# A graph network on one core: first products behind the casts, weight sums on TensorE, edge correction over tiles 8 to 10, third stage ahead of the branch

## The chip, the cores and the metric

One core of a Trainium2 chip. The metric is the device time of one execution in microseconds (us), smaller is better. The engines are TensorE (PE, with its weight loads PEld), VectorE (DVE), ScalarE (ACT), GpSimd (POOL) and SyncE (SP, which only issues transfers). They run beside each other and meet only at semaphores.

## The reference, cut to what matters

```python
def reference(x, adj, rel, Wq, bq, Wk, bk, W, a1, a2, W1, b1, ... W4, b4):   # x [1354, 512], adj [1354, 1354]
    # layer 0: scores only where a pair of rel (10000 edges) meets an edge of adj
    q, k = x[sub] @ Wq.T + bq, x[obj] @ Wk.T + bk                # 8 heads of 64
    scores = zeros.at[:, sub, obj].set(sum(q * k) / 8)           # elsewhere 0, outside adj -inf
    scores[:, i, i] = 1e-7
    x = layernorm(x + mean_over_heads(softmax(scores)) @ x)
    # layer 1: graph attention, 8 heads of 64
    Wh = x @ W;  e = leaky_relu(Wh @ a1 + (Wh @ a2).T, 0.2)
    h = elu(softmax(where(adj > 0, e, -9e15)) @ Wh)
    out = relu(relu(relu(h @ W1.T + b1) @ W2.T + b2) @ W3.T + b3) @ W4.T + b4
    return layernorm(x + out)
```

adj has about 5 ones in a row. In layer 0 nearly every score is zero, so a row's result is the plain sum of its neighbours over its degree, apart from the few rows (at most 128 edges in all) where an edge of rel lies on adj. These rows are computed exactly and put in afterwards: the edge correction.

## The kernel before

The 1354 nodes are 11 tiles of 128 rows (`NT`), the last with 74. The program has three stages.

`front` (the first two stages, one block of five engine programs). Stage one, tile by tile: `mask_code` (L784) makes adj == 1 as bf16, `flip` (L553) transposes it on TensorE, `turn` (L441) copies it to `near0`, `cut_diagonal` (L789) clears the diagonal on VectorE, and `degrees` (L566) counts ones with 11 small products. `mix(t, n)` (L575) is 11 products of 128x512 in bf16; x is split in three bf16 parts (`xpart` 0, 1, 2: hi, mid, lo), so a tile has mix 0, mix 1 and mix 2 into the one bank Y. `keep_y` (L482) copies Y, `residual` (L813 to 818) adds x and takes the statistics, `normalise`, `finish_norm` and `apply` (L454, L828 to 830, L458) make the normalised tile, `turn_x` and `keep_flip` (L585, L463) transpose it, `wh` (L591) multiplies it by `wcat` (W and 16 columns with the sums of W times a1 and a2), and `record` (L488) keeps the 528 numbers of each node as its record. `neighbours` (L795 to 808) lists up to 16 neighbours of a row with top-8 searches, `first_slots` and `slots_of` (L561, L468 to 1057) give them places. The columns of `wcat` come from `weight_sums` (L945, L948) on VectorE.

Stage two is the edge correction. GpSimd fetches adj at the 10000 pairs (79 gathers, L395). Then `meet`, `columns`, `places`, `one_hots`, `pick`, `slot_ends`, `unique_slots` find the up to 128 edges, `rows_of` fetches their rows, `turn_rows`, `queries`, `attend`, `spread_scores`, `top_scores`, `shares`, `own_rows`, `slot_rows` compute them, and the last transposes, products and scatters (L713, L591, L419, L425) put 128 corrected rows and records into DRAM. `make_tables` and what follows it turn the neighbour lists into gather indices (`nbr`, `owner`). A last chain on VectorE and TensorE (`ext8`, `ext`, `mid8`, `cnt3`) finds the largest scores and sets `flags`: 1 if the input is as sparse as this path wants.

`program` then loads the flag into registers of every engine and branches: `layer1_sparse` (stage three) or `dense_all`. Stage three gathers the records of neighbours (64 gathers of 128 rows, L1543), weighs them, sums them with products (L1776), does the four dense layers in pairs of tiles (L1743, L1811), and normalises tiles 0 to 7 at once, then tiles 8 to 10 (`norms`), with two groups of stores.

The order of the work is written by hand: each engine has its own loop over steps s = 0 to 11. On TensorE a step of the front is flip(s+1), first_slots(s), degrees(s), mix(s,0), turn_x(s-1), mix(s,1), mix(s,2), wh(s-1); the parts of the correction stand at s = 4 and 6 to 9. Ahead of the loop stands flip(0) and the turn of the biases, so mix(0,0) waits for flip(1) and for `count_ready`, that is neighbours(0). On VectorE neighbours(0), weight_sums(), neighbours(1) stand ahead of its loop, then a step is residual(s-1), parts of the correction, mask_code(s+2), finish_norm(s-1), cut_diagonal(s+1), neighbours(s+2). On SP each adj tile waits until the keys of the tile two before are made; adj(2), Wq, Wk, adj(3) stand ahead of its loop.

## Time and profile before

| what | value |
|---|---|
| median of 3 runs (lowest to highest) | 448.0 us (447.44 to 449.2) |
| the profiled execution | 447.14 us, span 444.2 us |
| mean granted TensorE clock | 0.885 |
| busy in the span: PE, PEld, DVE | 321.5, 195.1, 271.5 us |
| busy in the span: ACT, POOL | 163.5, 196.8 us |
| HBM read and written | 37.60 and 11.71 MB |

Times in the views are us from the start of the span. A line such as L575 is a line of the kernel above. Busy time is what an engine works; the brackets at the end of a row give how long it sat idle before it and who released it. The granted clock is 1.00 for the full 2.4 GHz of TensorE and 0.50 for 1.2 GHz. The chain of waits that the page prints begins only at 262.9 us, so the front is read from the timeline.

### The profile page before, as it was taken

Reading aid. Unit: us, or ns where it says so; the run is one execution under the profiler, and the core shown is the slowest. Engines: PE = TensorE matmul, PEld = TensorE weight load, DVE = VectorE, ACT = ScalarE, POOL = GpSimd, SP = SyncE. Lnnn points to the kernel's source line nnn. Section 1 sums busy time; section 2 is a strip of 40 time slices with the busy share of each in tenths; the row PEclk is TensorE's granted clock in tenths of the full one; section 3 lists DMA queues with packets and bytes.
Section 4 is the critical chain, followed back from the end, with each engine's and each line's share of the span. In section 5 each row is a group of like instructions: output and inputs, shape, how many; then the busy total and the mean of one; then the engine's idle time right before and its main releaser. Section 6 shows DMA issues by size and latency. Waiting matters only on the chain. (4 is left out here: it accounts for less than half of the span.)

```text
span 444.2 us, 5477 instructions
## 1 busy us (share of the span) xinstructions
PE 321.5 (72%) x1896; PEld 195.1 (44%) x1907; DVE 271.5 (61%) x653; ACT 163.5 (37%) x346; POOL 196.8 (44%) x167
## 2 busy tenths in 40 slices
PE   0118399999799984997966623767889999898840
PEld 0013155566466662454455412323365656564410
DVE  5899955661665849259143614647678786965660
ACT  2743246545755411446422114013234342325200
POOL 3788878877740020000000217888886877000100
PEclk9999689999999977999888755595989999899985
DMA  8926633322321131010133016565666656100131
GB/s 286 215 64 213 221 111 112 131 73 67 133 75 61 72 111 48 24 49 24 49 90 119 12 10 192 157 200 156 177 180 175 170 149 175 46 24 16 60 128 65
DMA packets 27323, 49.32 MB, mean 111 GB/s; under 512 B 10407, under 2 KB 11444, under 8 KB 27290
## 3 DMA queue, kind: packets, MB, share of 16 engines
q1 hardware_dynamic: 17406, 27.11, 18.6%
q0 software_dynamic: 8192, 18.96, 16.0%
q10 hardware_dynamic: 1692, 2.85, 1.9%
q8 instruction: 16, 0.26, 0.3%
q14 instruction: 17, 0.14, 0.1%
HBM read 37.60 MB, written 11.71 MB: 111 GB/s over the span
## 5 line engine op out<-in xcount | busy, mean ns | idle before, releaser
L395 POOL DMA_INDIRECT got<-in_adj,eidx x79 | 92.1, 1166 | 30.0 <-issue 23.6
L1543 POOL DMA_INDIRECT g_G<-node_records,nbr x64 | 89.7, 1402 | 23.0 <-issue 18.8
L1776 PE MATMUL Zg<-g_G,g_slots 128*128 128x512 f32 x128 | 63.0, 645 | 4.3 <-DVE g_G L1663 4.3
L591 PE MATMUL WP<-wcat,xT 128*128 128x264 f32 x176 | 46.1, 420 | 0.7 <-ACT xT L463 0.7
L1776 PEld LDWEIGHTS Zg<-g_G,g_slots 128*128 128x128 f32 x128 | 26.1, 207 | 34.5 <-issue 29.1
L591 PEld LDWEIGHTS WP<-wcat,xT 128*128 128x128 f32 x176 | 36.7, 210 | 9.1 <-ACT xT L463 1.0
L1663 DVE TENSOR_TENSOR g_G<-g_G,g_wgt 128x3072 f32<-128x3072 f32 (+1 forms) x11 | 35.8, 3254 | 0.0
L813 DVE SCALAR_TENSOR_TENSOR nodes<-nodes,scale,ybuf 128x512 f32<-128x512 f32 x11 | 8.2, 749 | 40.6 <-ACT ybuf L482 40.6
L575 PE MATMUL FY<-mlpn,near 128*128 128x512 bf16 x111 | 30.6, 429 | 1.1 <-issue 0.5
L405 POOL DMA_INDIRECT natural<-adj_x_rows,slotidx x1 | 1.0, 997 | 67.5 <-DMA adj_x_rows<-ybuf 67.5
L575 PE MATMUL FY<-xmid,near 128*128 128x512 bf16 x120 | 28.1, 381 | 0.1
L575 PE MATMUL FY<-xlo,near 128*128 128x512 bf16 x121 | 27.9, 379 | 0.0
L1576 ACT ACTIVATE g_o<-MPg,bias 128x256 f32<-128x256 f32 (+1 forms) x25 | 12.2, 496 | 36.3 <-PE MPg L1743 36.1
L1551 POOL TENSOR_TENSOR stat<-stat,g_half 128x8 f32<-128x8 f32 (+1 forms) x2 | 2.5, 1266 | 50.6 <-DVE stat L1689 50.6
L1743 PE MATMUL MPg<-g_encT,w1T 128*128 128x256 f32 (+1 forms) x80 | 21.6, 427 | 0.7 <-ACT g_encT L1583 0.7
L553 PE MATMUL MT<-identb,codet 128*128 128x128 bf16 x121 | 9.8, 237 | 16.5 <-DVE codet L784 16.5
L488 ACT COPY recb<-WP 128x264 f32<-128x264 f32 x11 | 4.2, 379 | 47.1 <-PE WP L591 46.5
L1811 PE MATMUL OPg<-w4T,g_o 128*128 128x512 f32 x44 | 19.9, 597 | 1.2 <-ACT g_o L1576 1.2
L1754 PE MATMUL SBg<-g_wgtb,g_slotsb 128*128 128x8 bf16 x192 | 6.5, 167 | 18.0 <-DVE g_wgtb L1660 18.0
L799 DVE MAX8 cand<-keys 128x8 f32<-128x339 f32 (+3 forms) x44 | 19.3, 500 | 0.4
L575 PEld LDWEIGHTS FY<-mlpn,near 128*128 128x128 bf16 x121 | 12.1, 107 | 15.2 <-issue 6.2
L585 PE MATMUL WP<-ident,nodes 128*128 128x128 f32 x44 | 7.8, 306 | 14.9 <-ACT nodes L458 14.9
(311 smaller groups left out, 602.4 us busy)
## 6 DMA issues: line engine op xcount, KB each, us to landing
adjt<-in_adj SPq DMA_DIRECT2D x10, 677.0 KB
node_records<-recb SPq DMA_DIRECT2D x10, 264.0 KB, 2.7
adj_x_rows<-ybuf ACTq DMA_DIRECT2D x10, 256.0 KB, 2.0
x_rows<-nodes SPq DMA_DIRECT2D x10, 256.0 KB
g_x<-x_rows SPq DMA_DIRECT2D x10, 256.0 KB, 3.1
nodes<-in_x SPq DMA_DIRECT2D x2, 1024.0 KB, 8.2
out<-g_x SPq DMA_DIRECT2D x1, 2048.0 KB
got<-in_adj,eidx POOLq DMA_INDIRECT x79
```

What stands on the lines that cost most here:

```text
L395: nc.gpsimd.indirect_dma_start(out=got[:, e:e + 1], out_offset=None, in_=adj.rearrange("a (b k) -> (a b) k", k=1), in_offset=bass.Indirect ...
L553: last = nc.tensor.transpose(MT[:, j * P:(j + 1) * P], codet[t % 2][:, j * P:(j + 1) * P], identb[:, :])
L575: last = nc.tensor.matmul(Y[:, :], near0[t % 2][:, j, :], xpart[n][:, j, :], start=(j == 0 and n == 0), stop=(j == NT - 1 and n == 2))
L591: last = nc.tensor.matmul(WP[:, half, 0:HR], rows[:, f, :], wcat[:, f, half * HR:(half + 1) * HR], start=(f == 0), stop=(f == FT - 1))
L799: top8 = nc.vector.max(cand[0:rows, 8 * k:8 * k + 8], keys[0:rows, c0:c1])
L813: STT(nodes[:, t, :], nodes[:, t, :], scale[:, t:t + 1], ybuf[t % 2][:, :], ALU.mult, ALU.add).then_inc(u_ready, 1)
L1543: nc.gpsimd.indirect_dma_start(out=G[t % 3][:, c, :], out_offset=None, in_=v["rec_dram"], in_offset=bass.IndirectOffsetOnAxis(ap=nbr[:, t, ...
L1576: nc.scalar.activation(dst, MP[:, m[0] % 2, 0:w], ACT.Relu, bias=bias[:, b:b + 1]).then_inc(mm_used, 1)
L1663: TT(g[:, 0:n], g[:, 0:n], wgt[t % 2][:, 0:n, :].rearrange("p c (h d) -> p c h d", d=1) .to_broadcast([P, n, HEADS, DK]), ALU.mult).then_i ...
L1743: last = nc.tensor.matmul(MP[:, m[0] % 2, 0:w], l, r, start=(n == 0), stop=(n == len(terms) - 1))
L1776: last = nc.tensor.matmul(Z[:, t % 2, :], slots[t % 2][:, c, :], G[t % 3][:, c, 0:D], start=(c == 0), stop=(c == chunks(t) - 1))
L1811: last = nc.tensor.matmul(OP[:, t % 2, :], o3[:, f, j * P:(j + 1) * P], w4T[:, f, :], start=(f == 0), stop=(f == 1))
```

## The change

- TensorE starts mix(0,0) after flip(0): each product waits only for its cast. flip(1) and the turn of W stand between its last products. first_slots(s) moves to the next step, turn_x(s-1), flip(s+1) and wh(s-1) stand behind mix(s,2).
- weight_sums: W is transposed on TensorE, a block-diagonal matrix `ablk` is made of a1 and a2, and 16 small products give the 16 columns; ScalarE copies.
- The mask, the cleared diagonal and the degree are one VectorE instruction; cut_diagonal and the 11 degree products are gone.
- The correction: columns and places at s = 8, one-hots in two parts (three buffers instead of two), picks in two parts and spread keys at 9, rows, queries, scores at 10 and after the loop. Wq and Wk are turned in four parts at s = 3 to 6.
- SP: biases and a1, a2 ahead of W; one adj tile is loaded per step, s+2 in step s.
- Stage three follows the front without a branch; the flag is finished in it and read after it; the dense path runs only if it is 0, and then writes the output anew. Its chain ext8, ext, mid8 stands at the head of stage three. The front's block ends without GpSimd's drain.
- Stage three normalises and stores tiles 8, 9 and 10 one by one.

```diff
@@ program
         front(nc, sem, v)
+        layer1_sparse(nc, sem, v)
         (flag,) = load_flag(nc, flags[0:1, 1:2])
-        with nc.If(flag == 1):
-            layer1_sparse(nc, sparse_sem, v)
-        with nc.Else():
+        with nc.If(flag == 0):
+            nc.all_engine_barrier()
...
             dense_all(nc, dense_sem, v)
@@ front
-        block = ctx.enter_context(nc.Block())
+        block = ctx.enter_context(nc.Block(no_gpsimd_drain=True))
@@ SP
+            for name, c0, k in (("a1", 13, 4), ("a2", 17, 4)):
+                sp.dma_start(brow[c0:c0 + k, :], v[name].rearrange("(c r) d -> c (r d)", r=2)).then_inc(bias_in, 16)
...
-            for t in range(NT):
-                if t + 4 < NT:
-                    load_adj(t + 4)
-                store_x1(t)
-                if t >= 1:
-                    store_record(t - 1)
+            for s in range(1, NT + 1):
+                store_x1(s - 1)
+                if s >= 2:
+                    store_record(s - 2)
+                if s + 2 < NT:
+                    load_adj(s + 2)
@@ ScalarE, in the loop of casts and behind it
+                    if t >= 8:
+                        keep_turned_w(t - 8)
...
+            keep_turned_w(3)
+            turn(1)
+            degrees(0)
...
+            nc.scalar.copy(wcat[:, :, D:], PA[:, 0:FT * 2 * HEADS].rearrange("p (t a) -> p t a", t=FT)
+                           ).then_inc(prods_ready, 1)
             act.wait_ge(numbered, 1)
+            keep_y(0)
@@ TensorE
+            def weight_sums():
+                pe.wait_ge(wt_used, FT)
+                pe.wait_ge(blk_ready, 4)
+                for t in range(FT):
+                    for c in range(FT):
+                        last = nc.tensor.matmul(PA[:, t * 2 * HEADS:(t + 1) * 2 * HEADS], wturned[:, c, t * P:(t + 1) * P],
+                                                ablk[:, c, :], start=(c == 0), stop=(c == FT - 1))
+                last.then_inc(sums_full, 1)
@@ mix(t, n), behind each product
+                    if t == 0 and n == 0 and j >= 7:
+                        if j == 7:
+                            pe.wait_ge(wcat_in, 16 * FT)
+                        if j == 9:
+                            flip(1)
+                        turn_w(j - 7)
@@ TensorE's loop
             flip(0)
+            mix(0, 0)
+            pe.wait_ge(bias_in, 112)
+            nc.tensor.transpose(MI[:, 32:53], brow[:, :], ident[0:21, 0:21]).then_inc(bias_full, 1)
+            mix(0, 1)
+            weight_sums()
+            mix(0, 2)
+            for s in range(1, NT):
+                pe.wait_ge(y_kept, s)
+                first_slots(s - 1)
+                mix(s, 0)
+                if 3 <= s <= 6:
+                    turn_weights(s - 3)
+                if s == 9:
+                    pick(0, 6)
+                if s == 10:
+                    turn_rows()
+                mix(s, 1)
+                if s == 8:
+                    columns()
+                if s == 9:
+                    pick(6, len(EC))
+                if s == 10:
+                    queries()
+                mix(s, 2)
+                if s == 8:
+                    places()
+                if s == 9:
+                    spread_keys()
+                if s == 10:
+                    pe.wait_ge(y_kept, s + 1)
+                    first_slots(s)
+                    spread_scores()
+                turn_x(s - 1)
                 if s + 1 < NT:
                     flip(s + 1)
                 if s == 9:
                     spread_unique()
+                wh(s - 1)
+            turn_x(NT - 1)
+            wh(NT - 1)
+            own_rows()
             make_tables()
@@ VectorE: mask_code
-                TS(codet[t % 2][0:rows, 0:N], adjt[t % 2][0:rows, :], 1.0, None, ALU.is_equal).then_inc(code_ready, 1)
+                STT(codet[t % 2][0:rows, 0:N], adjt[t % 2][0:rows, :], 1.0, offd[0:rows, at:at + N], ALU.is_equal, ALU.mult,
+                    accum_out=degree[0:rows, t:t + 1]).then_inc(code_ready, 1)
@@ VectorE's loop
             neighbours(0)
-            weight_sums()
-            neighbours(1)
...
+            for s in range(1, NT):
+                if s == NT - 1:
+                    unique_slots()
+                residual(s - 1)
+                if s == 1:
+                    finish_norm(s - 1)
+                if s == 9:
+                    place_edges()
+                    one_hots(0, 3)
+                if s == NT - 1:
+                    same_rows()
+                if s + 1 < NT:
+                    mask_code(s + 1)
+                if s > 1:
+                    finish_norm(s - 1)
+                if s == NT - 1:
+                    row_degrees()
+                if s == 9:
+                    one_hots(3, len(EC))
+                neighbours(s)
...
+            attend()
+            residual(NT - 1)
+            finish_norm(NT - 1)
+            top_scores()
+            shares()
+            list_rows()
             slot_rows()
+            fill_tables()
+            lonely()
@@ layer1_sparse
-        norms = ((0, FIRSTNORM), (FIRSTNORM, NT))
+        norms = ((0, FIRSTNORM),) + tuple((t, t + 1) for t in range(FIRSTNORM, NT))
```

## Rows read from the trace of the kernel before

**Rows 1.** Busy time by stretch: PE, PEld, DVE, ACT, POOL; granted clock, DMA share, GB/s
```profile
34.20:53.50 19.30, 10.74 (x63) 5.03 (x62) 18.89 (x38) 6.82 (x13) 15.37 (x13) 0.86 0.70 231
53.50:140.90 87.40, 80.86 (x496) 50.88 (x501) 48.39 (x144) 48.95 (x116) 59.47 (x52) 0.97 0.29 96
140.90:213.90 73.00, 58.66 (x334) 37.18 (x337) 47.16 (x123) 28.12 (x62) 3.00 (x3) 0.89 0.14 51
...
256.30:263.70 7.40, 0.00 (x0) 0.00 (x0) 0.00 (x0) 0.00 (x0) 0.00 (x0) 0.51 0.00 1
...
439.50:444.20 4.70, 0.00 (x0) 0.00 (x0) 0.00 (x0) 0.00 (x0) 0.00 (x0) 0.50 0.04 10
```
**Rows 2.** Timeline, start: start us, busy us, engine, line, operation, [idle before, releaser]
```profile
20.81 0.61 ACT L503 CAST mlpn<-nodes 128x512 bf16<-128x512 f32 x1
...
27.87 0.62 ACT L508 CAST xmid<-rest 128x512 bf16<-128x512 f32 x1 [0.78 <-DVE rest L963]
...
33.37 4.90 DVE L945 TENSOR_TENSOR turned<-wcat,w4T 128x512 f32<-128x512 f32 x8
...
34.24 4.36 PE L575 MATMUL FY<-mlpn,near 128*128 128x512 bf16 x11
```
**Rows 3.** Timeline of TensorE, a regular tile and the start of the next
```profile
81.51 2.32 PE L575 MATMUL FY<-mlpn,near 128*128 128x512 bf16 x10
84.58 0.66 PE L585 MATMUL WP<-ident,nodes 128*128 128x128 f32 x4 [0.74 <-ACT nodes L458]
...
89.82 3.72 PE L591 MATMUL WP<-wcat,xT 128*128 128x264 f32 x16
...
94.19 0.41 PE L566 MATMUL FMI<-onesb,near 128*128 128x1 bf16 x11
94.68 2.32 PE L575 MATMUL FY<-mlpn,near 128*128 128x512 bf16 x10
```
**Rows 4.** Timeline of TensorE, the turn of a tile behind the edge correction
```profile
174.81 1.12 PE L585 MATMUL WP<-ident,nodes 128*128 128x128 f32 x4 [6.60 <-ACT nodes L458]
```
**Rows 5.** Timeline, scores to corrected records
```profile
199.62 0.69 DVE L902 TENSOR_TENSOR d<-FPA,same 128x512 f32<-128x512 f32 x1 [3.18 <-PE FPB L652]
...
211.55 1.62 PE L657 MATMUL FPA<-natural,eqm 128*128 128x512 f32 x2 [3.66 <-DVE natural L924]
...
236.68 1.46 PE L668 MATMUL FMI<-ellb,slotT 128*128 128x18 bf16 x52
...
242.05 0.21 ACT L540 ACTIVATE c<-c 128x1 f32<-128x1 f32 x1
...
243.83 1.12 PE L713 MATMUL FPA<-ident,natural 128*128 128x128 f32 x4 [2.09 <-DVE natural L938]
...
252.97 1.00 POOL L425 DMA_INDIRECT node_records<-natural,slotidx x1 [6.81 <-ACT esd L490]
```
**Rows 6.** The four loads of W (L347): issue times in ns, then issue to landing
```profile
L347 SPq DMA_DIRECT2D wcat<-in_L_gnn_W x4: 596/2658/6140, 6.7 to 18.0; - x4
...
DMA to landing us min/median/max: 4.4/8.9/12.5
```
**Rows 7.** Groups by line and form: busy us, mean ns, idle before
```profile
L463 ACT COPY xT<-WP 128x512 f32<-128x512 f32 x11 | 6.4, 586 | 12.9 <-PE WP L585 12.9
...
L618 PE MATMUL FPB<-halves,hot 128*128 128x6 bf16 x79 | 6.1, 204 | 0.9 <-DVE hot L850 0.9
...
L644 PE MATMUL FPB<-turned,natural 128*128 128x512 f32 x8 | 3.6, 592 | 0.0
```
**Rows 8.** VectorE on the tile of adj: ns min/median/max
```profile
L784 DVE TENSOR_SCALAR codet<-adjt x11: 854/860/910, 11.1 to 172.0; 128x1354 bf16<-128x1354 f32 x10, 74x1354 bf16<-74x1354 f32 x1
L795 DVE SCALAR_TENSOR_TENSOR keys<-adjt,revn x11: 1557/1562/1565, 29.1 to 174.0; 128x1354 f32<-128x1354 f32 x10, 74x1354 f32<-74x1354 f32 x1
```
**Rows 9.** Timeline, the first scores of stage three
```profile
275.55 0.21 DVE L1648 TENSOR_TENSOR g_wgt<-g_G,g_here 128x48 f32<-128x48 f32 x1 [4.80 <-DMA g_G<-node_records,nbr]
```
**Rows 10.** DMA issues: KB each, median us from issue to landing
```profile
natural<-in_L_gnn_Wq SPq DMA_DIRECT2D x1, 1024.0 KB, 7.0
```

More of the change, by code:

```diff
@@ L215, in front @@
         adjt = [sb(f"adjt{k}", [P, N]) for k in range(2)]
-        codet = [sb(f"codet{k}", [P, NP], BF16) for k in range(2)]
+        codes = sb("codes", [P, 2 * NP], BF16)
+        codet = [codes[:, k * NP:(k + 1) * NP] for k in range(2)]
         rest = [sb(f"rest{k}", [P, D]) for k in range(2)]
@@ L224, in front @@
         turned = sb("turned", [P, 2, FT, D])
-        hot = [sb(f"hot{k}", [P, P, CC], BF16) for k in range(2)]
         nums = sb("nums", [P, P, CC], BF16)
@@ L235, in front @@
         column = keys[:, 0:NT * CT * KMAX].rearrange("p (s k) -> p s k", k=KMAX)
-        prods = turned[:, :, :, :]
-        abc = v["w4T"][:, :, :]
+        ablk = sb("ablk", [P, FT, 2 * HEADS])
+        ablkf = ablk[:, :, :].rearrange("p c a -> p (c a)")
+        wturned = turned[:, 0, :, :]
+        w_jobs = [([wcat[:, t, c * P:(c + 1) * P] for t in range(FT)], wturned[:, c, :]) for c in range(FT)]
+        MID = 1280
+        offd = sb("offd", [P, MID + N], BF16)
         same, penal, keq, ub, eqm = (sb(n, [P, P]) for n in ("same", "penal", "keq", "ub", "eqm"))
```

500 lines of the change are left out of this document (241 added, 259 removed).

## Prediction, made before the change was run

> **What bounds the kernel now.** I read the windows by stage first [rows 1], then the timeline of the first tile [rows 2], one regular tile [rows 3], the edge correction [rows 4] and the hand-over to the third stage [rows 5]. The profiled execution has a span of 444.2 us and a time of 447.14 us, so 2.9 us lie around the span; the median of the three runs is 448.0, 0.9 us above it. All sums below are made on the profiled execution.
>
> The reader is to see five stretches. (a) Until 34.2 us TensorE does next to nothing; its first product of a tile starts at 34.24 [rows 2], and tile 1 starts only at 53.5, a stretch in which TensorE is busy 10.74 of 19.30 us [rows 1]. It waits there for VectorE, which runs the weight sums (8 products, 4.90 us, then two reductions) between the neighbours of tile 0 and tile 1 [rows 2]. (b) From 53.5 to 140.9 TensorE is busy 80.86 of 87.40 us: it is the bound, and a regular tile takes 94.68 - 81.51 = 13.17 us [rows 3]. (c) From 140.9 to 213.9 it is busy 58.66 of 73.00 us: the edge correction, packed in tiles 7 to 9, stalls it, worst with 6.60 us ahead of the turn of a tile, where a normalisation stood behind one-hots, slot ends and same rows on VectorE [rows 1, 4]. (d) After the last tile a serial chain of all engines leads to the corrected records, whose store is issued at 252.97 [rows 5]. (e) Nothing at all runs from 256.3 to 263.7 (7.40 us: end of block, flag, branch), and 4.70 us pass at the very end after the last store [rows 1]. The third stage between them is not touched in its loop.
>
> **Start (first products behind the casts, weight sums on TensorE).** Removed ahead of tile 0: the waits for its neighbours and for the cleared diagonal. The first product of row block j can now follow the cast j. The new order puts a wait for all four weight loads ahead of the turn of weights at j = 7. Queued behind it on TensorE are the last three first products and the flip of tile 1; ScalarE then waits for the turned block inside its cast loop, and VectorE for the casts. The four loads are issued between 6.7 and 18.0 us and land 4.4 to 12.5 us later [rows 6]; seven small loads now go ahead of them on SP's queue, each issued in no more than the 0.6 us of the shortest of these four [rows 6], so up to 4 us, an estimate of 2.5. I take the last landing at about 18.0 + 2.5 + 6.5 = 27 us, bounds 25 and 33. The cast of block 7 starts at 20.81, the last one at 27.87 [rows 2], so the casts are held some 5 us and end near 33.4. Then mix 0,1 takes 11 x 0.2 to 0.4 us, the 16 fp32 products of the weight sums (16 columns) have no row: bounded by 16 x 0.25 = 4 and 16 x 0.5 = 8 us, I take 4 (warm TensorE), and mix 0,2 2.4 us. The clock is at its lower level at first: the first eleven products now take 4.36 us, a warm set of ten 2.32 [rows 2, 3]. With the copy of Y (0.6) and one turn of queues, tile 1 starts at 45.6 us instead of 53.5: **-7.9 us**, bounds -14 (weights in time) and -3 (weights late, low clock throughout).
>
> **Regular tiles.** Removed from TensorE per tile: 11 degree products (0.41 us, 0.49 to the next product [rows 3]) and the 0.74 us in which it waits for the normalised tile, since the turn of tile s-1 now stands after mix 2 of tile s. Added: the copy of the turned tile is no longer hidden under mix 1 and 2, because weight products now follow it directly: copy of Y, its store's issue and the copy of the turned block; a copy takes 0.59 [rows 7], so with the issue and the turns of semaphores the weight products start 1.65 us after the last mix product, of which turn and flip fill 1.1 with work. New tile: 3 x 2.37 (mix) + 1.65 + 3.56 (weight products, 3.72 busy [rows 3]) + 0.2 = 12.6 us. VectorE: the mask is no longer a fast tensor_scalar but a scalar_tensor_tensor with a sum; its nearest row is that of the keys, 1.56 us [rows 8], about 0.7 more than the mask takes now. VectorE's step is then about 9.6 us and ScalarE's 8.5, both under 12.6, so this is hidden; without cover it would cost 0.7 a tile. Tile 1 to tile 7: 6 x 12.6 + 4 x 1.0 for the turns of Wq and Wk (now in four parts) = 79.6 against 87.4: **-7.8 us**.
>
> **Edge correction over tiles 8 to 10.** Step 7 is regular. Step 8 holds the columns (0.5 late, met is made after the neighbours). In step 9 the 79 picks cost their 6.1 us [rows 7] and about 1.6 us of waiting: one-hots 3 to 9 stand behind mask and normalisation of tile 9 on VectorE. Step 10 holds the queries, 2 x 3.6 us busy [rows 7], and two turns of rows, 1.0. From the start of tile 7 to the last product of tile 10: 12.6 + 7.7 + 5.5 + 14.9 + 6.5 + 15.2 = 62.4 us; now that is 140.9 to 222.2, 81.3 us: **-18.9 us**. What goes is the 6.60 us stall and its like: the fast path of VectorE is no longer blocked for a whole correction.
>
> **What is given back behind the last tile.** The scores, whose spreading was before tile 9's second mix, now come after all products. Chain: last query, attend (4.4 us from 189.56, where it starts now), residual and normalisation of tile 10 (to +6.5 after the last product), then scores, exponent and shares as now, from 199.62 to 211.55, 11.9 us, less some 0.7 for a table load that is done early [rows 5]; lists 1.2; tables 5.4 as now (236.68 to 242.05 [rows 5]), and 1.6 to the slot rows; then 8.4 us from the turn of the slot rows at 243.83 to the end of the record's copy, 0.8 ahead of the store at 252.97 [rows 5]. The sum is 36 us against 30 now (222.2 to 252.2): **+6 us**. The front then ends at 223.7 instead of 252.2, 28.5 us earlier.
>
> **Hand-over, no branch.** Now the flag needs its chain of maxima and small products behind the record (to 256.3); the new stage needs the store alone, 0.8 + 2.3 us: **-1.0 us**. The chain of maxima (3.2 us) and the turns of the MLP weights now stand at the head of the third stage. They are covered by the first six gathers: VectorE waits 4.80 us for them, until 275.55, 11.9 us into the stage [rows 9], and the shifted chain is ready about 10 us in; if it were not covered it would cost up to 3.2. Four small flag operations behind the first scores: +0.4. The 7.40 us of nothing [rows 1] is block end, flag load and branch. Load and branch don't vanish, they move to the end, where all engines pay them one after the other with the end of the program, 4.70 us now. What goes is the leap over the dense code or the fetch behind it, and GpSimd's drain: bounds 0 and -5, I take -1.5, nearest to the first since only the drain is really taken out. **-1.1 us** together. A row shows the empty 7.40 us, and by it alone taking away the branch would give 5 us or more. The Trainium skill (Runtime: NRT & Kernel Launch, Instruction fetch mechanics) says that a taken branch out of the fetched window waits for a fetch of its target; by that rule the cost only changes place, since the new form leaps over the dense code at the end, and the sum would be 418 instead of 416.5. No row here tells the fetch from the rest.
>
> **Last norms.** Tiles 8, 9 and 10 are each normalised by themselves: two more rounds of four small operations, 0.8 us each, partly beside waits. The last store goes out 0.7 us later, but the 512 KB that now leave just ahead of it are gone by then. **0 us**, bounds -1.5 and +1.
>
> **Sum.** 447.1 - 7.9 - 7.8 - 18.9 + 6 - 1.0 - 1.1 + 0 = 416.4, and with 0.9 for the median 417.3. I forecast **417.5 us**.
>
> **Rivals.** (1) The weight loads take the place of the neighbours as the wait of the first tile: they land at 33 us or later, casts and masks are held, and the start gains nothing. For it: 12.5 us is the longest landing [rows 6], and Wq and Wk now follow at once without the wait of a mask. Against it: the shortest is 4.4 [rows 6]. Time 417.5 + 7.9 = 425. (2) In steps 9 and 10 VectorE becomes the bound: it has one-hots, mask, normalisation, neighbours, unique slots, same rows and attend in a row, and a normalisation that comes late stalls the turn again. Two such stalls of 6 us [rows 4] give 429. For it: VectorE is 47 of 73 us busy in that stretch now; against it: one-hots are cut in two so that the norm goes between. (3) **Slower than before:** the loads of adj. Load s+2 now stands behind two stores and leaves when the keys of tile s are made, at 7.5 us of a step, where now two tiles are fetched ahead; it must be there by 18.7 us (mask, norm and neighbours fit in behind it until then). Landing may take 11.2 us; each us more costs 9 us over the tiles, and from 14.5 us on the kernel is slower than before; at 16 us it takes 460. Against it: 1 MB of Wq lands in 7.0 us [rows 10] while the small gathers run, and these loads have 677 KB. (4) The change doesn't do what it says: the branch costs nothing where it is and more at the end, 421.
>
> **How the numbers follow.** Forecast, within 407 to 423: 0.68. Rivals 1 and 2, 423 to 432: 0.17. Rival 4 beyond its share in the forecast: 0.04. More gain than the bounds, under 407: 0.06. Between 432 and 446: 0.02. Slower (rival 3): 0.03. The range of 8 in 10 is 406 to 429. No measurable change, within 0.5% (about what a measurement of this kernel can tell), is nearly empty: 0.01; faster by more 0.96, slower by more 0.03.
>
> **What would show it.** Tile 1's first product near 45.6 us (start); a period of 12.6 us between tiles 2 and 7, with VectorE's mask near 1.6 us; no stall over 2 us ahead of a turn in tiles 8 to 10; last product of tile 10 near 188 us; record store issued near 224.5; third stage starting 4 to 6 us later; its first scores as far into the stage as now, 11.9 us; more than 4.7 us at the end. The prediction is wrong if the period is VectorE's or a load's, or if the wait at j = 7 reaches past 33 us.

## The result, and the profile after

The changed kernel takes 404.6 us (median of four runs, 403.8 to 407.1) against 448.0 for the kernel before: ratio 0.904, interval 0.899 to 0.909. Forecast were 417.5 us and a range of 406 to 429. The direction held; the gain was 43 us instead of 30, and the time is 1.4 us below the range. Measured twice more as a control, the same kernel gave 408.2 us (405.4 to 409.4) and 408.4 us (404.0 to 410.7). Runs more than 1.5% above the fastest of their kernel are slow ones and are left out wherever kernels are compared below, which leaves 405.4 us for the second control, 444.7 for b_nobranch, 405.1 for e_table and 405.6 for e_warm. The median of the ten runs of this kernel that remain is 406.1 us, which is just inside the forecast range. So the forecast is 11 to 13 us too high, and the time lies at the lower end of the range or up to 1.4 us below it.

The profiled execution of the kernel after took 407.14 us, with a span of 405.3 us, 40.0 us less than the profiled one of before. Its windows by stage answer to [rows 1] (columns as there):

```profile
15.10:41.90 26.80, 20.96 (x94) 11.78 (x97) 18.09 (x34) 15.63 (x34) 21.04 (x19) 0.94 0.58 168
41.90:122.30 80.40, 76.08 (x425) 49.22 (x432) 54.46 (x150) 50.23 (x116) 64.56 (x53) 1.00 0.34 112
122.30:188.20 65.90, 61.33 (x338) 37.71 (x342) 45.05 (x125) 28.20 (x71) 13.20 (x13) 0.92 0.23 80
188.20:227.20 39.00, 25.64 (x200) 17.50 (x200) 25.52 (x63) 13.96 (x30) 2.56 (x2) 0.74 0.19 61
227.20:230.90 3.70, 0.00 (x0) 0.00 (x0) 0.00 (x0) 0.00 (x0) 0.99 (x1) 1.00 0.05 18
...
400.60:405.30 4.70, 0.00 (x0) 0.00 (x0) 0.00 (x0) 0.00 (x0) 0.00 (x0) 0.50 0.03 9
```

The reader is to see that TensorE is busy in 76.1 of 80.4 us over tiles 1 to 6 and in 61.3 of 65.9 us over tiles 7 to 10; that the chain behind the last tile runs at a mean clock of 0.74; and that only 3.7 us, with a scatter of 1 us in them, lie between the record's copy and stage three, where 11.6 stood before (7.4 of them empty), while the 4.7 us at the very end have stayed.

Cut at the same marks in both traces, the 40 us are:

| stretch | before | after | change | forecast |
|---|---|---|---|---|
| start of span to tile 1's first product | 53.5 | 41.9 | -11.6 | -7.9 |
| tile 1 to tile 7 | 87.4 | 80.4 | -7.0 | -7.8 |
| tile 7 to the last product of tile 10 | 81.3 | 65.9 | -15.4 | -18.9 |
| last product to the end of the record's copy | 30.0 | 39.0 | +9.0 | +6 |
| copy to the first instruction of stage three | 11.6 | 3.8 | -7.8 | -2.1, with all below |
| stage three, to the issue of its last store | 169.0 | 164.8 | -4.2 | +0.4, in the -2.1 |
| last store to the end of the span | 11.5 | 9.6 | -1.9 | 0 |
| outside the span | 2.9 | 1.8 | -1.1 | in the -2.1 |

Timeline of TensorE at the start (answers to [rows 2]; start us, busy us, engine, line, operation, idle before):

```profile
21.72 0.61 PE L632 MATMUL FY<-mlpn,near 128*128 128x512 bf16 x1 [0.79 <-ACT mlpn L520]
22.12 1.07 PE L605 MATMUL FPA<-ident,wcat 128*128 128x128 f32 x4
...
33.11 3.72 PE L613 MATMUL FPA<-ablk,turned 128*128 128x16 f32 x32 [0.29 <-ACT ablk L536]
...
41.87 2.53 PE L632 MATMUL FY<-mlpn,near 128*128 128x512 bf16 x11
```

The turn of W (L605) follows the product of its block without idle time: W was there by 22.1, not at 27. Casts, not W, pace the first products. The eleven traces with this start, unchanged, have tile 1 at 40.3 to 43.5 us. A regular tile (answers to [rows 3]) and the mask (to [rows 8]):

```profile
55.04 2.32 PE L632 MATMUL FY<-mlpn,near 128*128 128x512 bf16 x10
...
61.94 0.60 PE L648 MATMUL WP<-ident,nodes 128*128 128x128 f32 x4
...
63.77 3.83 PE L654 MATMUL WP<-wcat,xT 128*128 128x264 f32 x16 [0.61 <-ACT xT L471]
...
67.79 1.46 PE L632 MATMUL FY<-mlpn,near 128*128 128x512 bf16 x6
```
```profile
L840 DVE SCALAR_TENSOR_TENSOR codes<-adjt,offd x11: 1558/1560/1569, 10.6 to 149.2; 128x1354 bf16<-128x1354 f32 x10, 74x1354 bf16<-74x1354 f32 x1
```

The period is 12.75 us (13.62 in steps 3 to 6, with the turns of Wq and Wk), its only idle time the 0.6 us for the copy of the turned block, and the mask takes 1.56 us. Step 9 with the picks (answers to [rows 4]) and the chain behind the last tile (to [rows 5]), all engines:

```profile
153.12 1.25 PE L681 MATMUL FPB<-halves,d 128*128 128x6 bf16 x16
154.62 4.47 PE L632 MATMUL FY<-xmid,near 128*128 128x512 bf16 x10 [0.24 <-issue]
...
165.55 0.70 PE L687 MATMUL FPA<-d,ones 128*128 128x256 f32 x2 [2.18 <-DVE d L918]
166.08 0.62 PE L648 MATMUL WP<-ident,nodes 128*128 128x128 f32 x4
```
```profile
190.32 2.01 PE L716 MATMUL FPA<-d,ones 128*128 128x512 f32 x2 [1.12 <-DVE d L955]
...
196.27 0.68 DVE L964 TENSOR_TENSOR d<-FPA,same 128x512 f32<-128x512 f32 x1
...
207.33 1.96 PE L721 MATMUL FPA<-natural,eqm 128*128 128x512 f32 x2 [2.35 <-DVE natural L986]
...
210.00 1.55 PE L732 MATMUL FMI<-ellb,slotT 128*128 128x18 bf16 x52 [0.71 <-DVE ellb L1009]
...
215.74 1.28 ACT L580 ACT_TABLE_LOAD   x1
217.03 0.20 ACT L580 ACTIVATE c<-c 128x1 f32<-128x1 f32 x1
217.27 0.16 DVE L998 RECIPROCAL c<-c 128x1 f32<-128x1 f32 x1 [5.59 <-ACT c L580]
218.82 1.12 PE L782 MATMUL FPA<-ident,natural 128*128 128x128 f32 x4 [3.50 <-DVE natural L1000]
...
220.61 5.76 PE L654 MATMUL WP<-wcat,natural 128*128 128x264 f32 x16 [0.68 <-ACT natural L582]
...
226.95 0.19 ACT L498 COPY esd<-WP 128x16 f32<-128x16 f32 x1
227.94 0.99 POOL L433 DMA_INDIRECT node_records<-natural,slotidx  x1 [6.80 <-ACT esd L498]
230.94 0.24 POOL L1578 IOTA g_rows<- 128x128 f32 x1 [2.00 <-POOLq L209]
```

The turn behind the picks waits no longer for its tile (it stood 6.60 us in [rows 4]); a wait of 2.18 us for VectorE, in the edge correction's L687, is left just ahead of it. The ten products of mix 1 take 4.47 us instead of 2.3 to 2.5, at a granted clock of 0.50 behind the picks. The 16 weight products of the corrected rows take 5.76 us, as they did before the change, where the same 16 take 3.83 in a regular tile. A table load of ScalarE (1.28 us) lies on the chain, and VectorE and TensorE wait for what stands behind it.

### The profile page after: what moved, and what is told of

It reads as the page before. It is cut to its first block and busy times, and to the rows that moved or that the text cites. A ratio compares the mean times of both kernels' runs of the same rounds, so it can differ in the third digit from the quotient of the medians.

```text
span 405.3 us, 5349 instructions
## 1 busy us (share of the span) xinstructions
PE 321.5 (79%) x1821; PEld 194.1 (48%) x1834; DVE 271.8 (67%) x655; ACT 164.9 (41%) x355; POOL 203.4 (50%) x169
## 5 line engine op out<-in xcount | busy, mean ns | idle before, releaser
L403 POOL DMA_INDIRECT got<-in_adj,eidx x79 | 97.0, 1228 | 30.9 <-issue 23.8
L654 PE MATMUL WP<-wcat,xT 128*128 128x264 f32 x176 | 42.9, 398 | 6.0 <-ACT xT L471 6.0
L654 PEld LDWEIGHTS WP<-wcat,xT 128*128 128x128 f32 x176 | 33.2, 194 | 13.2 <-ACT xT L471 7.9
L1592 POOL TENSOR_TENSOR stat<-stat,g_half 128x1 f32<-128x1 f32 (+1 forms) x4 | 3.3, 825 | 48.7 <-DVE stat L1730 48.7
L490 ACT COPY ybuf<-FY 128x512 f32<-128x512 f32 x11 | 6.4, 585 | 35.9 <-PE FY L632 35.9
L1810 PE MATMUL MPg<-g_encT,w1T 128*128 128x256 f32 (+1 forms) x80 | 19.9, 402 | 0.7 <-ACT g_encT L1624 0.7
L593 PE MATMUL MT<-identb,codes 128*128 128x128 bf16 x121 | 10.3, 244 | 12.4 <-DVE codes L840 12.4
L632 PEld LDWEIGHTS FY<-xlo,near 128*128 128x128 bf16 x121 | 12.2, 103 | 15.1 <-issue 2.9
L466 ACT ACTIVATE nodes<-nodes,stat 128x512 f32<-128x512 f32 x11 | 8.9, 813 | 25.1 <-DVE stat L882 25.1
L632 PEld LDWEIGHTS FY<-xmid,near 128*128 128x128 bf16 x121 | 12.2, 102 | 14.2 <-issue 2.5
```

What stands on the lines that cost most here:

```text
L403: nc.gpsimd.indirect_dma_start(out=got[:, e:e + 1], out_offset=None, in_=adj.rearrange("a (b k) -> (a b) k", k=1), in_offset=bass.Indirect ...
L466: nc.scalar.activation(nodes[:, t, :], nodes[:, t, :], ACT.Identity, scale=stat[:, 3, t:t + 1], bias=stat[:, 2, t:t + 1]).then_inc(normed, 1)
L593: last = nc.tensor.transpose(MT[:, j * P:(j + 1) * P], codet[t % 2][:, j * P:(j + 1) * P], identb[:, :])
L632: last = nc.tensor.matmul(Y[:, :], near0[t % 2][:, j, :], xpart[n][:, j, :], start=(j == 0 and n == 0), stop=(j == NT - 1 and n == 2))
L654: last = nc.tensor.matmul(WP[:, half, 0:HR], rows[:, f, :], wcat[:, f, half * HR:(half + 1) * HR], start=(f == 0), stop=(f == FT - 1))
L1810: last = nc.tensor.matmul(MP[:, m[0] % 2, 0:w], l, r, start=(n == 0), stop=(n == len(terms) - 1))
```

## Experiments on the hand-over

The theory: the 7.4 us of nothing were GpSimd's drain, which stands behind its own scatter of records. Rivals: the branch, or the load of the flag.

**a_drain.** The kernel after, with the drain back.

```diff
-        block = ctx.enter_context(nc.Block(no_gpsimd_drain=True))
+        block = ctx.enter_context(nc.Block())
```

> The changed kernel with GpSimd's drain put back at the end of the front's block; nothing else. In the kernel before, 11.55 us pass from the end of the last record copy to the first instruction of stage three, in the changed one 3.8 us. Theory D (the drain behind the indirect transfers is the empty time): the stage starts 4 to 6 us later, 409 to 411 us. Theory B (load of the flag and the branch are the empty time): 0 to +0.5 us, about 405. My recorded theory had under 1.5 us for it.

416.4 us (ratio to before 0.930, interval 0.925 to 0.935). The first instruction of stage three, on GpSimd:

```profile
225.77 1.00 POOL L433 DMA_INDIRECT node_records<-natural,slotidx  x1 [7.41 <-ACT esd L498]
235.92 0.24 POOL L1578 IOTA g_rows<- 128x128 f32 x1 [9.15 <-POOLq L209]
```

From the end of the record's copy (224.96) it is 10.96 us against 3.80: the drain costs 7.16 us. The rest of the 9 to 12 us by which the median rose is not in the gap. What the drain spends its time on is not shown. It is not the scatter's landing, which comes 2.3 us after its issue, at 228.1, 7.8 us ahead of stage three (from 226 to 236 us: issue, times, us to landing):

```profile
node_records<-natural,slotidx POOLq DMA_INDIRECT x1, 2.3
```

**b_nodrain.** The kernel before, with that line changed the other way.

```diff
-        block = ctx.enter_context(nc.Block())
+        block = ctx.enter_context(nc.Block(no_gpsimd_drain=True))
```

> The kernel before with the drain at the end of the front's block taken out; branch left where it is. Theory D: 4 to 6 us faster than before, 442 to 444. Theory B: within 0.5 us of before, 448.

440.6 us (0.983, 0.979 to 0.987).

```profile
253.77 0.19 ACT L490 COPY esd<-WP 128x16 f32<-128x16 f32 x1
...
259.02 0.24 POOL L1537 IOTA g_rows<- 128x128 f32 x1 [3.25 <-POOLq L204]
```

The gap is 5.06 us instead of 11.55: one line is worth 6.5 us, with branch and flag load in place.

**b_nobranch.** The kernel before, third stage ahead of the flag as in the change, drain kept.

```diff
+        layer1_sparse(nc, sem, v)
         (flag,) = load_flag(nc, flags[0:1, 1:2])
-        with nc.If(flag == 1):
-            layer1_sparse(nc, sparse_sem, v)
-        with nc.Else():
+        with nc.If(flag == 0):
```

> The kernel before with only the order of stages changed: stage three follows the front without a branch, the flag (still made in the front, with its chain) is read after it, the dense path runs only if it is 0; drain kept. Theory B (the branch costs where it stood and hardly anything at the end): 4 to 6 us faster, 442 to 444. Theory D: within 1 us of before. Recorded theory (load and branch only change place): 446.5 to 448, with 4.7 us at the end growing to 10.

445.2 us, 444.7 without the slowest (0.989, 0.983 to 0.995). The gap is 10.95 us, 0.6 less than before. Outside the span lie 1.6 to 1.9 us in its four runs; with the branch ahead of stage three it was 2.7 to 4.7 in the runs of before and 2.5 to 4.4 in those of b_nodrain. The medians of before are 4.2 and, in the call of b_both, 3.7, against 1.7 here and 1.8 in b_both: the branch is worth 1.9 to 2.6 us there.

**a_load.** The kernel after, with one more flag load at the boundary, of a cell that is filled early.

```diff
         front(nc, sem, v)
+        load_flag(nc, flags[0:1, 0:1])
         layer1_sparse(nc, sem, v)
```

> The changed kernel with one more load of a flag value into the registers of all engines between the front and stage three, without a branch on it. If the load is a large part of the empty 7.4 us: +2 to +5 us, 407 to 410. If the branch itself or the drain is: under +1 us.

406.8 us (0.906, 0.902 to 0.911), the gap 3.79 us: the load costs nothing there.

**b_both.** The kernel before with the edits of b_nodrain and b_nobranch together.

> The kernel before, with both parts of the hand-over and nothing else of the change: the third stage follows the front without a branch and the front's block ends without GpSimd's drain. The prediction took 1.5 us for the two together. By the runs that did one part alone, the drain is worth 6.5 us in the gap and the branch 0.5 us in the gap and about 2 us outside the span: if the two add, the gap between the copy of the record and the third stage is 4 to 4.6 us, and the time 447.6 - 6.5 - 2.5 = 438.5 us. Rival (the branch's fetch hides under the drain, and shows once the drain is gone): the gap falls below 4 us and the time below 437. Rival (they don't add): 441 or more.

439.2 us (0.979, 0.973 to 0.984).

```profile
251.53 0.19 ACT L492 COPY esd<-WP 128x16 f32<-128x16 f32 x1
...
256.17 0.24 POOL L1539 IOTA g_rows<- 128x128 f32 x1 [2.64 <-POOLq L206]
```

The gap is 4.45 us. The drain is 6.5 us with the branch and 6.5 without it, the branch 0.6 us with the drain and without it: the two add, and no fetch was hidden under the drain.

**e_end.** The kernel after, with the drain left out at the end of stage three too.

```diff
-        block = ctx.enter_context(nc.Block())
+        block = ctx.enter_context(nc.Block(no_gpsimd_drain=True))
```

> The kernel after, with the drain of GpSimd left out at the end of the third stage's block as well. Theory D (a drain costs only while transfers of GpSimd are outstanding in front of it): GpSimd's last gather of the third stage has long landed when the block ends, so nothing goes: 4.7 us from the last landing of a store to the end as now, time within 1 us of the kernel after (404.6, ratio to before 0.904). Rival (a drain has a fixed price of some 7 us wherever it stands): it is hidden in part behind the stores' 4.7 us of landing, and 2 to 3 us go from the end: 402.

409.3 us (0.916, 0.910 to 0.921). From the last store's issue (397.96) to the end of the span it is 9.9 us, 9.6 with the drain: nothing is gained by leaving it out here. That doesn't show that this drain is free, and so doesn't decide between the two theories. In the kernel after, GpSimd's last work of the stage is this:

```profile
393.27 0.54 POOL L1592 TENSOR_TENSOR stat<-stat,g_half 128x1 f32<-128x1 f32 x1 [2.44 <-DVE stat L1730]
```

It ends at 393.8, and the last store lands at 400.6. A drain of a fixed 6.5 to 7.2 us would be over at 400.3 to 401.0, hidden beside that wait. The median itself is 4.7 us above that of the kernel after and 1.1 above the first control; the trace shows a start 1.4 us later.

## Experiments on the front and the last norms

**e_wlate.** The kernel after, with the loads of W issued behind Wq and Wk.

```diff
+            for k, name in enumerate(("Wq", "Wk")):
+                sp.dma_start(natural[:, k, :, :], v[name].rearrange("(t p) f -> p t f", p=P)).then_inc(wq_in, 16)
             for t in range(FT):
...
-            for k, name in enumerate(("Wq", "Wk")):
-                sp.dma_start(natural[:, k, :, :], v[name].rearrange("(t p) f -> p t f", p=P)).then_inc(wq_in, 16)
```

> The kernel after, with the four loads of W issued behind Wq and Wk instead of ahead of them. It tries the step of the prediction by which the first products wait for W at block 7. In the kernel after W is there by 22.1 us, and TensorE is held by the casts, not by W. If the hold is as predicted, each us that W lands behind the cast of block 7 (about 22 us) holds casts and tile 1 by the same: with 2 MB more ahead of it W lands at 28 to 34 us, tile 1's first product comes 5 to 10 us later than 41.9, and the time is 410 to 415 us. Rival: the casts run on ahead of W (ScalarE not held), only the turn of W shifts, and tile 1 starts within 2 us of now: 405 to 407.

413.1 us (0.923, 0.916 to 0.930).

```profile
21.58 0.61 PE L632 MATMUL FY<-mlpn,near 128*128 128x512 bf16 x1 [0.79 <-ACT mlpn L520]
28.01 1.11 PE L605 MATMUL FPA<-ident,wcat 128*128 128x128 f32 x4 [5.83 <-DMA wcat<-in_L_gnn_W]
```

W is there at 28.0, and tile 1 starts at 46.6 instead of 41.9. That is the case that the prediction had reckoned with (W at 27, tile 1 at 45.6): the hold is real, the landing was misjudged. The shift of 4.7 us (3.1 to 6.3 against all eleven traces with the usual start) is just under the 5 to 10 expected.

**e_mask2.** The kernel after, with the instruction of mask and degree run twice a tile.

```diff
+                link(STT(codet[t % 2][0:rows, 0:N], adjt[t % 2][0:rows, :], 1.0, offd[0:rows, at:at + N], ALU.is_equal, ALU.mult,
+                    accum_out=degree[0:rows, t:t + 1]))
                 STT(codet[t % 2][0:rows, 0:N], adjt[t % 2][0:rows, :], 1.0, offd[0:rows, at:at + N], ALU.is_equal, ALU.mult,
                     accum_out=degree[0:rows, t:t + 1]).then_inc(code_ready, 1)
```

> The kernel after, with the instruction that makes mask and degree (1.56 us) run twice per tile on VectorE. It tries the step by which the longer mask is hidden under TensorE's 12.7 us a tile. If VectorE has 3 us of slack a tile, tiles 1 to 7 take 80.4 us as now (at most 0.2 more a tile), the edge correction 0 to 2 us more: 405 to 408. Rival (VectorE is the bound or next to it): 1.6 us a tile, tiles 1 to 7 take 90, time 418 or more.

414.8 us (0.929, 0.924 to 0.935). From tile 2 on the period is as it was: tiles 2 and 3 start at 60.74 and 73.49, 12.75 us apart. The 1.6 us a tile are hidden where TensorE is the bound, up to tile 7; tile 8, with the columns, is 1.0 us longer. But tile 1 starts 4.3 us later (46.2; 2.7 at the least, against 43.5), since in the start the mask stands ahead of the first flip (tile 0 starts 1.6 us later) and beside the casts, and tile 1 is 1.4 us longer, by half clock (its first mix takes 4.13 us). The expected 405 to 408 had left out the start.

**e_unsplit.** The kernel after, one-hots and picks of step 9 in one piece.

```diff
                 if s == 9:
-                    pick(0, 6)
+                    pick(0, len(EC))
...
-                if s == 9:
-                    pick(6, len(EC))
...
-                    one_hots(0, 3)
+                    one_hots(0, len(EC))
...
-                if s == 9:
-                    one_hots(3, len(EC))
```

> The kernel after, with the one-hots and the picks of step 9 in one piece: all ten groups of one-hots on VectorE ahead of mask and normalisation, all 79 picks behind mix 0 of tile 9. By the prediction's step (the cut in two lets the normalisation go between, and what goes is the stall ahead of the turn) the turn of tile 8 waits again: +3 to +6 us between the starts of tiles 9 and 10 (24.9 us in the kernel after). Rival: turn, flip and weight products stand behind mix 2 now, some 10 us later than the picks, and this order alone took the stall away; the normalisation is then ready at about 157, before mix 2 ends, and the step stays within 1 us of 24.9, or gets shorter by the second low-clock mix that is not there.

405.6 us (0.906, 0.902 to 0.910; control of the same call 408.2, 0.910, 0.905 to 0.915).

```profile
155.13 0.59 PE L681 MATMUL FPB<-halves,hot 128*128 128x6 bf16 x7
155.97 4.17 PE L632 MATMUL FY<-xmid,near 128*128 128x512 bf16 x10 [0.24 <-issue]
...
163.88 0.70 PE L687 MATMUL FPA<-d,ones 128*128 128x256 f32 x2 [1.36 <-DVE d L916]
164.42 0.60 PE L648 MATMUL WP<-ident,nodes 128*128 128x128 f32 x4
```

Tiles 9 and 10 start 22.25 us apart instead of 24.91, and the wait for VectorE ahead of the turn is 1.36 us instead of 2.18. The normalised tile is made here:

```profile
158.64 0.81 ACT L466 ACTIVATE nodes<-nodes,stat 128x512 f32<-128x512 f32 x1 [13.46 <-DVE stat L880]
```

It is ready at 159.5, while the turn stands at 164.4. Behind mix 0 and the picks, where the turn stood before, TensorE would have waited from 155.7 to 159.5; with the cut the tile is ready at 152.7, which is early enough for either place. So the new place behind mix 2 alone takes the stall away, and the cut in two, to which the prediction gave the gain, isn't needed for it. What the cut costs varies: in the eleven traces that have it tiles 9 and 10 start 22.8 to 25.4 us apart, median 24.9, and in the two without it 22.25. The program between is the same in the eleven; in a_drain (22.90) mix 1 takes 3.62 us and what follows the turn runs at full clock, in the kernel after mix 1 takes 4.47 and flip and weight products run at 0.76. So the 2.7 us are 0.5 of waiting and order, and the rest a lower clock that came in most executions with the cut.

**e_table.** The kernel after, with a dummy square root behind the record of the last tile.

```diff
             record(NT - 1)
+            nc.scalar.activation(epsrow[:, 0:1], dg1[:, 0:1], ACT.Sqrt)
```

> The kernel after, with a dummy square root on ScalarE right behind the record of the last tile, so that the table for the deviations of the edge correction (1.28 us at 215.74 in the trace of the kernel after) is loaded while ScalarE waits. If the table stands on the chain behind the last tile, the copy of the corrected record ends 1.3 us earlier behind the last product (39.0 - 1.3 = 37.7 us) and the time is 403.3. Rival: the exponentials in between load their table anew, so it buys nothing: the load stays at the same place, 404.6 or 1.3 more.

405.7 us, 405.1 without the slowest (0.903, 0.893 to 0.912), not to be told from the kernel after by its time. In the trace the table is loaded at 205.12, beside TensorE's work:

```profile
205.12 1.28 ACT L575 ACT_TABLE_LOAD   x1
...
213.41 0.16 DVE L999 RECIPROCAL c<-c 128x1 f32<-128x1 f32 x1 [4.18 <-ACT c L581]
```

VectorE's wait is 1.4 us shorter (5.59 to 4.18). From the last product to the end of the record's copy it is 36.5 us. Without the dummy this takes 39.0 us in the kernel after and 37.8 to 37.9 in the traces that, like this one, spread the scores at full clock (a_drain, a_load, e_mask2, e_norm2, e_unsplit); against these it is the same 1.4 us. Their weight products take 6.3 us too, so the 6.35 here are not the dummy's.

**e_warm.** The kernel after, with dummy products where TensorE waits behind the last tile; `keep_warm(4)` stands behind the own rows, `keep_warm(8)` behind the tables, and three products ahead of each round of these but the first.

```diff
+            def keep_warm(n):
+                for _ in range(n):
+                    nc.tensor.matmul(Y[:, :], near0[0][:, 0, :], xpart[1][:, 0, :], start=True, stop=True)
```

> The kernel after, with dummy products of 128x512 in bf16 on TensorE where it waits in the chain behind the last tile (4 behind the own rows, 3 in each round of the tables, 8 behind the tables), nothing else changed; it adds work, the output is the same. If the low clock is what makes the 16 weight products of the corrected rows 5.76 us and their turn 1.12 us, both come back to 3.8 and 0.6 us and the copy of the record ends 2 to 2.5 us earlier behind the last product: 402 us. Rival: the dummies delay the tables, or the clock stays low all the same: 0 to +2 us.

406.8 us, 405.6 without the slowest (0.905, 0.896 to 0.914), against 408.2 for the control, inside the spread.

```profile
205.08 1.12 PE L721 MATMUL FPA<-natural,eqm 128*128 128x512 f32 x2 [2.35 <-DVE natural L994]
...
216.50 0.66 PE L790 MATMUL FPA<-ident,natural 128*128 128x128 f32 x4 [1.76 <-DVE natural L1008]
...
217.83 3.83 PE L654 MATMUL WP<-wcat,natural 128*128 128x264 f32 x16 [0.67 <-ACT natural L582]
```

The weight products are back at 3.83 us, and from the start of the own rows to the end of the record's copy it is 17.4 us instead of 19.8: 2.4 us, as expected. In the kernel after the own rows themselves, ahead of the dummies, run at half clock (1.96 us); against the five traces in which they don't (1.12 us, then 20.3 to 20.4 us to the end of the copy) it is 3.0 us.

**e_norm2.** The kernel after, with the norms of stage three in two groups as before.

```diff
-        norms = ((0, FIRSTNORM),) + tuple((t, t + 1) for t in range(FIRSTNORM, NT))
+        norms = ((0, FIRSTNORM), (FIRSTNORM, NT))
```

The stores and the rounds of variance and normalisation follow it (not shown).

> The kernel after, with the norms of the third stage as in the kernel before: tiles 0 to 7, then 8 to 10 at once, two groups of stores. By the prediction this term is 0 (bounds -1.5 and +1). The traces had the last store issued as late, but the wait for its landing 6.7 us before and 4.7 after: +1 to +2 us here, in the wait of SP for the last store. Rival: three norms one by one cost VectorE about as much as the store saves: within 0.5 us.

411.7 us (0.920, 0.914 to 0.925), 3.6 above the control. SyncE's waits for stores, first of the kernel after, then of this one (line, what it waited for, us in total, times, longest):

```profile
SPq L1525 <- DMA out<-g_x: 4.7, 1, 4.7
```
```profile
SPq L1525 <- DMA out<-g_x: 6.9, 1, 6.9
```

From the last store's issue to the end of the span it is 12.05 us here, 9.66 in the control of the same call and 9.3 to 10.0 in all traces with single norms: the last term was worth 2.4 us (2.0 to 2.7), beyond its bound of 1.5.

**a_again, a_again2.** The kernel after, unchanged, with the calls of e_unsplit, e_warm and e_norm2, and of b_both and e_best.

> The kernel after, unchanged, as the control for the other kernels run with it: 403 to 409 us, since the kernels that differ from it in nothing on the path ran at 405 to 409.

> The kernel after, unchanged, as the control for the two kernels run with it: 404 to 409 us.

408.2 us (0.910, 0.905 to 0.915) and 408.4 us, 405.4 without the two slowest (0.904, 0.899 to 0.910). Their fronts agree with the first trace (record's copy ends at 226.6 and 226.7, against 227.1); what differs is stage three, 167.5 and 168.8 us against 164.8.

**e_best.** The kernel after with the edits of e_unsplit, e_table and e_warm.

> The kernel after with three things together: one-hots and picks of step 9 in one piece (-2.6 us between the starts of tiles 9 and 10 when alone), the dummy square root that loads ScalarE's table early (-1.3), the dummy products that keep TensorE's clock up behind the last tile (-2.4). It adds work only, the output is the same. If they add, the copy of the corrected record ends at 227.1 - 6.3 = 221 us and the time is 6 us under the control of the same call: 399 to 402 us. Rival (early clock is spent again: the clock falls later, in the head of the third stage): half of it, 403 to 405.

401.6 us (0.898, 0.893 to 0.903), the lowest median of all, 3.8 us under the 405.4 of its control; the intervals of the two ratios overlap. The window of the chain behind the last tile and a row in it:

```profile
185.30:218.90 33.60, 25.36 (x219) 16.67 (x218) 24.92 (x59) 14.07 (x31) 2.56 (x2) 0.95 0.23 71
```
```profile
214.26 3.83 PE L655 MATMUL WP<-wcat,natural 128*128 128x264 f32 x16 [0.68 <-ACT natural L583]
```

The record's copy ends at 218.9 against 226.7 in the trace of the control: 7.8 us earlier, 2.9 of them in step 9 and 5.3 behind the last product (the start is 0.4 later). Behind the last product it is 33.5 us; against the 37.8 to 37.9 of the traces that spread the scores at full clock this is 4.3 us, about e_table's 1.4 and e_warm's 3.0 together, so these two add. The last 1.0 us is no effect of the edits. The spread of the scores takes 1.8 us here and 3.5 in the kernel after and in both controls, but it takes 1.8 also in six of the eleven traces with the cut step 9 (a_drain, a_load, e_mask2, e_norm2, e_table, e_warm).

## Why the prediction was wrong, step by step

**The step that failed** is the one on block end, flag load and branch: "Load and branch don't vanish, they move to the end", with "bounds 0 and -5, I take -1.5, nearest to the first since only the drain is really taken out". The drain alone is 6.5 to 7.2 us (three pairs of traces), beyond the bound for all three together; the branch is 0.6 us in the gap and 1.1 us (the two profiled executions) to 2.6 us (medians) outside the span; the flag load is nothing. In the traces drain, branch and outside come to 8.2 us where 1.5 were taken. What the drain does in its 6.5 to 7.2 us stays open. The shift of the store (0.8 + 2.3 us instead of the flag chain) was forecast at -1.0 and is 3.80 against 4.45 in b_both, -0.65. And nothing moved to the end: 4.7 us follow the last landing in both kernels.

Of the rule of the Trainium skill (Runtime: NRT & Kernel Launch, Instruction fetch mechanics), by which a taken branch may wait for a fetch of its target, the trace says this. In the empty stretch of before one packet of instructions moves, at its head (256.3 to 263.7: queue, packets, MB, share), and from 256.9 to 263.7 no transfer of any kind:

```profile
q14 instruction: 1, 0.01, 0.4%
```
```profile
DMA packets 0, 0.00 MB, mean 0 GB/s; under 512 B 0, under 2 KB 0, under 8 KB 0
```

The packet starts at 256.40, 4.2 us behind the record's copy. In b_nobranch, where no branch stands there, one starts 4.2 us behind the copy as well (257.93). In the last 4.7 us of both kernels there are a few packets of instructions, 5 before and 4 after. So the empty stretch was not spent on a fetch, and packets of instructions move at the end in either form. The sum of 418 that the rule gave was as far off as the other; the row of the empty 7.4 us, "by it alone 5 us or more", was the better guide.

**Start: short by 3.7 us.** The hold of the casts at block 7, on which the sum was built, did not happen. The mis-sized term is the last landing of W, "18.0 + 2.5 + 6.5 = 27 us, bounds 25 and 33"; it is under 22.1, ahead of both bounds. The weight sums were put right (4 us forecast, 3.7 measured), and with W at 28.0 the hold came and tile 1 started at 46.6 (e_wlate). The bound of -14 for weights in time held. Rival 1 did not come.

**Regular tiles: right.** Period 12.75 for 12.6 forecast (the terms listed add to 12.5), tiles 1 to 7 in 80.4 for 79.6, mask 1.56 us as its nearest row said. That VectorE has slack for it is shown by e_mask2. Rival 3 did not come: in this stretch TensorE waits for the copy of the turned block alone, not for VectorE and not for a load of adj.

**Edge correction: short by 3.5 us, and wrong in its cause.** Tiles 7, 8 and 10 took 12.7, 12.9 and 15.4 us, as forecast (12.6, 13.2, 15.2); the whole miss is tile 9, 24.9 us where 14.9 + 6.5 = 21.4 were reckoned. Nearly all of it is the clock, for which the forecast had no term: mix 1 takes 4.47 us instead of 2.54 (granted 0.50), and behind the 2.18 us wait the flip 1.36 instead of 0.78 and the weight products 4.59 instead of 3.73 (granted 0.76), 3.4 us in all. "One-hots are cut in two so that the norm goes between" was not needed to take the stall away; in one piece the step takes 22.3 us, 1.6 of them half clock behind the picks. Of rival 2 (VectorE as the bound in steps 9 and 10) two waits of 0.9 and 2.2 us are there, not two of 6.

The last product of tile 10 ends at 188.15, and the forecast said 188. That is luck: the start is 3.7 us early, the regular tiles 0.8 and the edge correction 3.5 us late, and they cancel.

**Behind the last tile: short by 3.0 us.** It is 39.0 us for 36, and the terms of that 36 add up to 6.5 + 11.2 + 1.2 + 5.4 + 1.6 + 8.4 = 34.3 only; 1.7 stand in no term. From the last product to the scores (L964, 196.27) it is 8.1 us for 6.5: the spread of the scores runs at half clock, 1.7 us longer than at full clock, and where it doesn't (a_drain) the same way is 6.4. From there to the own rows it is 11.1 for 11.2. From the own rows to the turn of the slot rows it is 11.5 for 8.2: the tables start 2.7 us behind the own rows and not 1.2, and a table load of 1.3 stands behind them on the chain (e_table), for which the prediction had deducted another, of 0.7. From the turn to the end of the copy it is 8.3 for 8.4. Half clock on the weight products and the turn is no part of the miss, since it stood in the row of before too (turn 1.12 us there); taking it away with dummies is 2.4 to 3.0 us of further gain (e_warm). The Trainium skill (TensorE: Matmul & The Clock Gate, Part 1: The HAM clock gate) says that the clock follows how busy the engine has been; the rows of e_warm, 5.76 us back to 3.83 by idle time filled with dummies, agree.

**Last norms: "0 us, bounds -1.5 and +1".** It was -1.9 between the traces of before and after and -2.4 by e_norm2. The mechanism named (512 KB are gone ahead of the last store) was right and under-priced.

**Stage three: forecast at +0.4, measured at -4.2, of which the change explains 1.8 at most.** In the four traces with the third stage as it was (before, b_nodrain, b_nobranch, b_both) it takes 167.6 to 169.5 us, mean 168.6, in the twelve with the changed one 164.8 to 168.8, mean 166.8: 1.8 us less on average, and the ranges overlap. At a granted clock of 0.91 to 0.92 between 60 and 80 us into it, it is 167.6 to 169.0 in three of the old ones and 167.5 in the one new one. In the twelve traces that have the changed third stage and single norms, its length follows the granted clock in that window: 164.8 and 165.1 us at 1.00, 165.6 to 166.2 at 0.93 and 0.94, 167.3 to 168.8 at 0.85 to 0.92. Such a window, first of the kernel after, then of its second control:

```profile
290.90:310.90 20.00, 19.87 (x124) 12.21 (x121) 14.31 (x26) 8.22 (x16) 16.59 (x12) 1.00 0.62 172
```
```profile
290.50:310.50 20.00, 19.87 (x105) 12.79 (x102) 14.52 (x27) 8.64 (x17) 14.38 (x11) 0.87 0.59 159
```

TensorE is busy throughout in both. What decides when the clock comes is open; it was not tried. It also leaves open why a_drain lost 9 to 12 us in the median where the gap gives 7.2.

## What to carry to other kernels

A stretch in which nothing runs and nothing is transferred is worth an experiment of one line before it is priced: here GpSimd's drain was the dearest thing at a stage boundary. That leaving it out gains nothing elsewhere doesn't make it free: look first what it may be hidden under. A chain in which TensorE waits or runs small products half of the time is to be costed from rows at half clock (6.0 of 11.5 us busy at a granted 0.51, from the own rows to the turn), and so is what follows a run of narrow products; dummy products in its waits can give that back. Before two single traces are compared to price an edit, the same stretch of all traces that share the code shows how far the clock alone moves it: step 9 by 2.7 us, stage three by 4. When an operation is both moved and split, undo the split alone before it gets the credit.

## What was not expected of the hardware

- GpSimd's drain behind one indirect store of 128 rows: 6.5 to 7.2 us, nearly all of it after that store had landed (7.8 us from its landing to stage three in a_drain, 0.7 in the kernel after).
- In e_unsplit TensorE is busy for 5.7 of 5.9 us with 79 products of six columns, and its granted clock falls in them (0.74 in the mean): ten products of 512 columns behind them take 4.2 us instead of 2.5. Behind 48 such products, with one wait of 0.9 us in them, it is 3.4 to 4.5 us (e_warm, the kernel after).
- A branch whose arm holds the whole third stage costs 1.1 to 2.6 us outside the span, more than in it (0.6 us).
- The same kernel took 404.6, 408.2 and 405.4 us in three sets of runs; in their traces the clock of one stretch of stage three is the largest difference.
